# Feed-forward in groups of 1024 tokens with feature-major outputs, and attention two units ahead

**Profiler page.** One profiled execution on the slowest core, in us unless ns is written; L12 is line 12 of the kernel. 1 busy time (PEld: TensorE's weight loads), 2 busy tenths in 40 slices (PEclk: granted clock), 3 DMA queues, 4 the chain that ended last, 5 costly groups with the idle time before them and its releaser, 6 DMA issues.

```text
span 1606.0 us, 27587 instructions; the slowest of 8 cores (1582.2 to 1606.0 us)
## 1 busy us (share of the span) xinstructions
PE 1470.5 (92%) x7490; PEld 610.8 (38%) x7490; DVE 1001.7 (62%) x1806; ACT 778.2 (48%) x2442; POOL 762.6 (47%) x708
## 2 busy tenths in 40 slices
PE   3998785679976999999999999999999999999996
PEld 1444442224332443344333433343334333444442
DVE  3897664553665637863787368736873687357732
ACT  1222243444444545664566456645664566455641
POOL 2776643533543435543455345534553555354433
PEclk9999898889988999999999999999999999999998
DMA  9599869992699617951796169516961596157412
GB/s 207 153 201 196 180 165 188 219 193 42 148 221 207 145 51 195 241 142 36 187 251 155 25 191 259 146 33 186 253 155 37 172 251 171 34 160 204 116 23 80
DMA packets 234206, 249.79 MB, mean 156 GB/s; under 512 B 177220, under 2 KB 177477, under 8 KB 233928
## 3 DMA queue, kind: packets, MB, share of 16 engines
q1 hardware_dynamic: 224344, 217.86, 53.4%
q0 software_dynamic: 9712, 30.18, 12.6%
HBM read 202.06 MB, written 38.28 MB: 150 GB/s over the span
## 4 chain that ended last, share of the span: by engine, by line
PE 65%; DMA 6%; issue 4%; DVE 4%; POOL 4%; SPq 3%; ACT 1%; DVEq 0%; POOLq 0%; ACTq 0%
PE ps_f L875 21%; PE ps_f L847 15%; PE ps_f L856 15%; PE ps_m L909 7%; PE ps_s L817 4%; POOL p_sb L677 3%; DMA wgut<-wgu_i 2%; PE ps_m L893 2%; DVE negm L941 2%; SPq L755 1%; DMA xn_fm<-xn_tm 1%; PE ps_m L906 1%; SPq L760 1%; DMA dT_sb<-d_sb 1%; DMA scr_gu<-wgut 1%
## 5 line engine op out<-in xcount | busy, mean ns | idle before, releaser
L1027 ACT ACTIVATE p_sb<-ps_s,negm 128x256 bf16<-128x256 f32 x1024 | 475.5, 473 | 341.6 <-DVE negm L941 339.8
L677 POOL TENSOR_TENSOR p_sb<-p_sb,rl 128x1024 bf16<-128x1024 bf16 x256 | 479.1, 1892 | 18.7 <-POOL rl L671 0.6
L847 PE MATMUL ps_f<-xn_fm,wgut 128*128 128x512 bf16 x1536 | 377.1, 390 | 34.5 <-DMA wgut<-wgu_i 33.3
L941 DVE TENSOR_REDUCE negm<-ps_s 128x2 f32<-128x512 f32 x512 | 328.2, 683 | 78.1 <-PE ps_s L817 76.3
L856 PE MATMUL ps_f<-xn_fm,wgut 128*128 128x512 bf16 x1536 | 366.9, 382 | 6.0 <-DVE u_sb L970 5.5
L671 POOL TENSOR_TENSOR rl<-rz,lamc 128x8 f32<-128x8 f32 x128 | 26.6, 208 | 669.1 <-DVE rz L948 669.0
L1046 ACT ACTIVATE tnh<-ps_f,zbias 128x512 f32<-128x512 f32 x256 | 175.6, 686 | 219.2 <-PE ps_f L875 185.1
L875 PE MATMUL ps_f<-wdA,h_sb 128*128 128x512 bf16 x1024 | 232.1, 380 | 0.0
L856 PEld LDWEIGHTS ps_f<-xn_fm,wgut 128*128 128x128 bf16 x1536 | 150.3, 99 | 195.8 <-issue 22.7
L847 PEld LDWEIGHTS ps_f<-xn_fm,wgut 128*128 128x128 bf16 x1536 | 137.1, 99 | 219.5 <-issue 89.1
L970 DVE SCALAR_TENSOR_TENSOR u_sb<-tnh,ps_f 128x512 bf16<-128x512 f32 x192 | 130.6, 680 | 134.3 <-ACT tnh L1046 133.9
(11 more groups left out here) (85 smaller groups left out, 985.6 us busy)
## 6 DMA issues: line engine op xcount, KB each, us to landing
wgut<-scr_gu SPq DMA_DIRECT2D x168, 512.0 KB, 4.5
xw<-x_ffn SPq DMA_DIRECT2D x32, 512.0 KB, 5.7
out<-xw SPq DMA_DIRECT2D x32, 512.0 KB, 3.1
xc<-x_ffn SPq DMA_DIRECT2D x28, 512.0 KB, 5.2
wgut<-wgu_i POOLq DMA_DIRECT2D x24, 512.0 KB, 10.9
xa_f<-x_attn SPq DMA_DIRECT2D x17, 512.0 KB, 13.3
q_sb<-scr_q SPq DMA_DIRECT2D x68, 128.0 KB, 6.1
scr_q<-rst SPq DMA_DIRECT2D x8, 1024.0 KB, 13.1
```

The source lines that it names most:

```text
L677: e.tensor_tensor(p4, p4, rl[:, (u // 2) % 4, i:i + 4].unsqueeze(2).to_broadcast([128, 4, 256]), ALU.mult).then_inc(s_sc, 1)
L847: ins = e.matmul(ps_f[gate_use(i) % 3][:], wgut[i % NWB][:, k, :], xn_fm[grp % 2][:, k, :], start=(k == 0), stop=(k == 7))
L941: e.tensor_reduce(negm[:, u % 4, 2 * h:2 * h + 2], ps_s[(2 * u + h) % 3][:], AX.X, ALU.max, negate=True).then_inc(s_mx, 1)
L1027: ins = e.activation(p_sb[u % 4][:, h, p, :], ps_s[(2 * u + h) % 3][:, p, :], AF.Exp, bias=negm[:, u % 4, i:i + 1], scale=1.0, accum_out=z ...
```

**Starting point.**

| what | value |
|---|---|
| time, median of 3 runs | 1608.46 us (1601.75 to 1645.64) |
| profiled execution | 1607.56 us |
| its span, slowest core | 1606.0 us (cores: 1582.2 to 1606.0 us) |
| busy PE, DVE, ACT, POOL | 1470.5, 1001.7, 778.2, 762.6 us |
| matrix products: gate+up, down, output, scores, values | 744.0, 353.1, 124.7, 101.1, 41.2 us |
| DMA: loads of weight tiles from the scratch | 168 of 512 KB, 4.5 us each to landing |
| DMA: casts of weight tiles, main stage | 24 of 512 KB, 10.9 us each to landing |
| DMA share and rate, whole span | 66.5% of 16 engines, 156 GB/s |

**Task.**

```
xn = layernorm(x)                                    # x: 2 x 16384 x 1024, float32
q1, q2 = rope(xn @ Wq1), rope(xn @ Wq2)              # 16 heads of 64
k1, k2 = rope(xn @ Wk1), rope(xn @ Wk2); v = xn @ Wv # 2 heads of 64
# windows of 256 tokens, one every 128 tokens; lam is a clipped scalar
a = softmax(q1 k1^T / 8) v - lam * softmax(q2 k2^T / 8) v
s = concat_of_windows(a)[:, :L] @ Wout + bout
g = silu((silu(xn @ wg^T) * (xn @ wu^T)) @ wd^T)     # int32 weights / 127, hidden 3072
out = x + s * g
```

**Patch.** Feed-forward groups have 1024 tokens (4 groups of 64 steps, 48 and 16). Each gate/up tile is loaded once for two steps, one per half of 512 tokens; all 24 tiles are cast in group 0, two steps apart, stored, and read from the scratch in the three later groups. The down weights no longer stay in SBUF: they are cast to a scratch in the first stage and stream in, one tile of 128 features x 3072 for each of the 16 down steps of a group. Down and output products now have features on partitions and 512 tokens as columns, so the output bias is one value per partition, added by DVE with the gating, and the 64 bias matmuls go; the residual and the output have this layout in DRAM too. Down steps score two units of attention instead of one, so that the 256 units end with step 204 of 256. The output products of a group lie in its down steps; they and the products with v alternate between two PSUM banks instead of one. The normalised tokens have one buffer of 1024 instead of two of 512, refilled during the down steps. In the first stage the rope tables have a buffer per block instead of two, the order of chunks, tables and q weights is new, and 8 chunks of the feed-forward part are normalised instead of 4.

```diff
-TGRP = 512
-NGRP = QPC // TGRP
+HT = 512
+NH = QPC // HT
+NGRP = NH // 2
-NCK = ACH + 4
+NCK = ACH + 8
+ORDER = [*range(12), 17, 12, 13, 14, 15, 18, 19, 16, 20, 21, 22, 23, 24]
-NWB = 4
-NPRE = 16
+NWB = 3
+NWD = 3
-SPG = 32
+NM = 48
+ND = 16
+SPG = NM + ND
+UNITS = []
+for _s in range(NST):
+    _u = sum(map(len, UNITS))
+    UNITS.append(list(range(_u, min(_u + (2 if NM <= _s < SPG else 1), NU))))
+LN_AT = {SPG * g + 45 + 2 * c: 8 * g + c for g in range(NGRP - 1) for c in range(8)}
...
# first stage, GpSimd
-                        if pp >= 9 and pp % 3 == 2 and (pp - 9) // 3 < NDA // 2:
-                            i = 2 * ((pp - 9) // 3)
-                            e.dma_start(out=wdA[:, i:i + 2, :], ...).then_inc(s_wd, 16)
+                        if 10 <= pp < 34 and pp % 3 == 1:
+                            ct = (pp - 10) // 3
+                            e.dma_start(out=scr_wd[ct * 128:(ct + 1) * 128, :],
+                                        in_=wd_i[ct * 128:(ct + 1) * 128, :]).then_inc(s_pd[ct], 16)
-                        if pp >= 10 and pp % 3 == 1 and (pp - 10) // 3 < 24 - NPRE:
-                            m = NPRE + (pp - 10) // 3
-                            e.dma_start(out=scr_gu[m * 128:(m + 1) * 128, :], ...)
...
# main stage, GpSimd
+                    def cast_tile(w):
+                        e.wait_ge(s_up, 2 * (w - NWB) + 2)
+                        e.wait_ge(s_cs[w % NWB], 16 * ((w - NWB) // NWB + 1))
+                        e.dma_start(out=wgut[w % NWB][:].rearrange("p k n -> p (k n)"),
+                                    in_=wgu_i[w * 128:(w + 1) * 128, :]).then_inc(s_cv[w], 16)
+                        if s < NM and s % 2 == 0 and NWB <= s // 2 + 2 < 24:
+                            cast_tile(s // 2 + 2)
...
# main stage, SyncE
+                        if s < NM and s % 2 == 0:
+                            store_tile(s // 2)
+                        if is_m(s) and s % 2 == 0 and 24 <= m_index(s) // 2 + 2 < 24 * NGRP:
+                            load_tile(m_index(s) // 2 + 2)
+                        if NM < s <= NST and not is_m(s - 1) and d_index(s - 1) + NWD < ND * NGRP:
+                            load_down(d_index(s - 1) + NWD)
...
# main stage, TensorE
-                            ins = e.matmul(ps_f[down_use(dd) % 3][:], h_sb[:, k, tt * 128:(tt + 1) * 128],
-                                           wd_block(k)[:, half * 512:(half + 1) * 512], ...)
+                            ins = e.matmul(ps_f[down_use(dd) % 3][:], wd_sb[dd % NWD][:, k, :],
+                                           half_of(h_sb[:, k, :], hf), ...)
-                        e.matmul(ps_m[:], ones3[:], bias3[:, half * 512:(half + 1) * 512],
-                                 start=True, stop=False)
-                            ins = e.matmul(ps_m[:], a_sb[t % 3][:, k, :],
-                                           wout_sb[:, k, half * 512:(half + 1) * 512], ...)
+                            ins = e.matmul(ps_m[TURN["op", j] % 2][:], wout_sb[:, k, ct * 128:(ct + 1) * 128],
+                                           a_sb[hh % NA][:, k, :], ...)
+                    for s in range(NST):
+                        us = UNITS[s]
+                        if us:
+                            scores(us[0])
+                        if is_m(s):
+                            gate(m_index(s))
+                        else:
+                            down(d_index(s), 0)
+                        if len(us) == 2:
+                            scores(us[1])
+                        if is_m(s):
+                            up(m_index(s))
+                        else:
+                            down(d_index(s), 1)
+                        if s in OUT_AT:
+                            project_out(OUT_AT[s])
+                        if s in VALUE_AT:
+                            values(VALUE_AT[s])
```

More of the change, by code:

```diff
@@ L31 @@
 NTB = len(TB)
-NCK = ACH + 4
+NCK = ACH + 8
+ORDER = [*range(12), 17, 12, 13, 14, 15, 18, 19, 16, 20, 21, 22, 23, 24]
+SLOT = dict(zip(range(4, NCK), [2, 4, 6, 8, 10, 12, 14, 15, 17, 19, 20, 22, 23, 25, 26, 28, 29, 31, 32, 34, 35]))
+NEED = [max(ORDER.index(c) for c in range(t0 // 128, (t0 + tn) // 128)) + 1 for t0, tn in TB]
 NPS = 8
 NPP = 9 * NTB
-NDA = 16
-NWB = 4
-NPRE = 16
[L42 to L71, removed]
+NWB = 3
+NWD = 3
+STATS_AT = {SLOT[i] - 4: i for i in range(5, NCK)}
 SHIFT_AT = {p + 1: i for p, i in STATS_AT.items()}
-XT_AT = {chunk_slot(i): i for i in range(4, NCK)}
-LOADX_AT = {max(chunk_slot(i) - 8, 0): i for i in range(7, NCK)}
+XT_AT = {p: i for i, p in SLOT.items()}
+LOADX_AT = {max(SLOT[i] - 8, 0): i for i in range(7, NCK)}
 assert len(LOADX_AT) == NCK - 7
-SPG = 32
+NM = 48
+ND = 16
+SPG = NM + ND
 NST = SPG * NGRP
[L80 to L83, removed]
+NU = 256
+NJ = 8 * NH
+NEND = NST + 3
+NA = 3
+NG = 6
+NX = 4
+UNITS = []
+for _s in range(NST):
+    _u = sum(map(len, UNITS))
+    UNITS.append(list(range(_u, min(_u + (2 if NM <= _s < SPG else 1), NU))))
+assert sum(map(len, UNITS)) == NU
+STEP_OF = {u: s for s, us in enumerate(UNITS) for u in us}
 def _core_tables(qq):
@@ L93, in is_m, with recip_step, combine_step, value_step @@
 def is_m(s):
-    return s < NST and s % SPG < 24
+    return s < NST and s % SPG < NM
 def m_index(s):
-    return (s // SPG) * 24 + s % SPG
+    return (s // SPG) * NM + s % SPG
 def d_index(s):
-    return (s // SPG) * 8 + s % SPG - 24
+    return (s // SPG) * ND + s % SPG - NM
 def m_step(i):
-    return (i // 24) * SPG + i % 24
+    return (i // NM) * SPG + i % NM
 def d_step(dd):
[L110 to L129, removed]
+    return (dd // ND) * SPG + NM + dd % ND
+def recip_step(v):
+    return STEP_OF[2 * v + 1] + 1
+def combine_step(u):
+    r = recip_step(u // 2)
+    return r + 2 if u % 2 and not NM <= r + 1 <= SPG + 1 else r + 1
+def value_step(qd):
+    return combine_step(4 * qd + 3) + 2
+def by_step(f, n):
+    at = {}
+    for i in range(n):
+        at.setdefault(f(i), []).append(i)
+    return at
+RECIP_AT = by_step(recip_step, NU // 2)
+COMBINE_AT = by_step(combine_step, NU)
+VALUE_AT = {value_step(qd): qd for qd in range(NU // 4)}
+OUT_STEP = []
+for _j in range(NJ):
+    OUT_STEP.append(max(d_step(_j), value_step(8 * (_j // 8) + 7) + 1, OUT_STEP[-1] + 1 if _j else 0))
+OUT_AT = {s: j for j, s in enumerate(OUT_STEP)}
+assert len(VALUE_AT) == NU // 4 and max(OUT_STEP) < NST
+LN_AT = {SPG * g + 45 + 2 * c: 8 * g + c for g in range(NGRP - 1) for c in range(8)}
+SHARED = []
+for _s in range(NEND):
+    SHARED += [("op", OUT_AT[_s])] if _s in OUT_AT else []
+    SHARED += [("av", VALUE_AT[_s])] if _s in VALUE_AT else []
+TURN = {use: n for n, use in enumerate(SHARED)}
+Q_AT = {STEP_OF[16 * (b - 2) + 8] + 2: b for b in range(2, ACH)}
 def build_nc():
@@ L178, in build_nc @@
         s_kc = [mksem(f"s_kc{i}") for i in range(2)]
-        s_b3 = mksem("s_b3")
+        s_bc = mksem("s_bc")
         s_qs = [mksem(f"s_qs{i}") for i in range(NTB)]
[L181 to L184, removed]
+        s_cv = [mksem(f"s_cv{i}") for i in range(24)]
+        s_pd = [mksem(f"s_pd{i}") for i in range(8)]
         s_qb = [mksem(f"s_qb{i}") for i in range(2)]
@@ L380, in _ @@
                             load_x(LOADX_AT[pp])
[L381 to L387, removed]
+                        if pp in (4, 11, 17, 18):
+                            load_tab({4: 1, 11: 2, 17: 3, 18: 4}[pp])
                         if pp % 9 == 2 and pp >= 9:
@@ L444, in _ @@
                     for tb in range(NTB):
[L445 removed]
+                        e.wait_ge(s_axv, NEED[tb])
                         for p in range(9):
@@ L582, in build_nc @@
         s_cs = [mksem(f"s_cs{i}") for i in range(NWB)]
+        s_wd = [mksem(f"s_wd{i}") for i in range(NWD)]
         s_wo = mksem("s_wo")
         s_x = mksem("s_x")
-        s_xw = [mksem(f"s_xw{i}") for i in range(3)]
-        s_out = [mksem(f"s_out{i}") for i in range(3)]
+        s_xw = [mksem(f"s_xw{i}") for i in range(NX)]
+        s_out = [mksem(f"s_out{i}") for i in range(NX)]
         s_st = mksem("s_st")
@@ L592, in build_nc @@
         s_xe = mksem("s_xe")
-        s_xv = [mksem(f"s_xv{i}") for i in range(2)]
+        s_xv = mksem("s_xv")
         s_ga = mksem("s_ga")
@@ L615, in build_nc @@
             ps2 = lambda n, s, d: c2.enter_context(nc.psum_tensor(n, s, d))
-            wdB = sb2("wdB", [128, 24 - NDA, E], BF16)
+            wd_sb = [sb2(f"wd_sb{i}", [128, 24, 128], BF16) for i in range(NWD)]
             wout_sb = sb2("wout_sb", [128, 8, E], BF16)
[L618 to L621, removed]
+            xw = [sb2(f"xw{i}", [128, HT], F32) for i in range(NX)]
             xc = sb2("xc", [128, E], F32)
@@ L714, in _ @@
                                         ).then_inc(s_wo, 16)
-                        if s - 3 in LN_AT:
-                            rsqrt(LN_AT[s - 3])
-                        if s % 2 == 0 and 2 <= s < NU + 2:
-                            signs((s - 2) // 2)
-                            scale(s - 2)
```

(120 more changed lines are left out.)

330 lines of the change are left out of this document (124 added, 206 removed).

**Predicted.** The prediction took PE to bound the main stage and summed first stage 216, steady pace 1274, tail 8, group 0 losses 35 and down steps 5 to 1538 us. It forecast 1540 us, range 1505 to 1588 us.

**After the run.** New time over old: 0.9536, so faster.

The changed kernel takes 1533.4 us (median of 4 runs, 1528.0 to 1536.35), the kernel before, run beside it, 1610.3 us: ratio 0.9536, 95% interval 0.9483 to 0.9588. The medians are of all runs, the ratio of the runs in the fast state alone. The prediction was 1540 us, 1505 to 1588 us. The profiled execution took 1536.35 us; its slowest core spans 1534.8 us, its fastest 1497.3 us.

A forecast was written before the change was run, and what follows sets the result against it.

The forecast's parts named there:

- Where the kernel is bound: Main stage: PE bounds it; 97 us over its pace, mostly between 240 and 480 us, the rest in the tail.
- The bias products: Main stage: removing 64 products, 24.8 us busy, and 4.4 us of PSUM bank waits yields about 22 us.
- The rest of the pace: Steady groups: all other product counts and weight bytes stay, so the pace falls only about 22 us, to 1274 us.
- Two units in a step: Down steps: two attention units, the output product and a 768 KB weight load each add 5 us in all.
- Group 0's casts: Group 0: casts and stores spread over 48 steps; 35 us of stall and slow clock left of about 70.
- First stage and tail: Start and end: first stage 216 us with earlier tables and four more chunks; tail about 8 us over the pace.
- strongest counter-case: All 64 down steps: bound by DMA and softmax, each 1.5 us longer, group 0 still losing 70 us; about 1669 us.

**Why the prediction was right in sum, and where its terms were wrong.**

The kernel went from 1610.3 to 1533.4 us against 1540 us predicted. The main cause is that the tensor engine's steady pace fell from 162.3 us for 512 tokens to 312.4 us for 1024: 49 us for the 4096 tokens of a core. About 22 us of that are the 64 bias products that are gone; the rest has the size of what the layer norm of the next group cost in the gate/up steps, which it left. The second gain is the tail. The sum came out within 7 us by luck: in the profiled execution the steady pace was 24 us better than its term and the first stage 10 us better, and the down stage of group 0 with what it pushes on was about 39 us worse than its term, 32 us without work that only moved.

**Where the kernel is bound: right.** The prediction read the tensor engine as the bound, with excess over a steady pace at the start of the main stage and in the tail. After the change the engine has no idle time from 640 us to its last product.

**The bias products: right, 22 to 27 us.** The prediction took 22 us for the removal of 64 products of 3 rows and their waits; it had read 24.8 us busy and 4.4 us of waits and did not say why it counted 22 of these 29. With the products alone taken out of the kernel before, they gave 2.8 us a group, 22 us; put back alone into the changed kernel they cost 6.8 us in each steady down stage, 0.42 us each. A product with 3 rows of 128 in use, put between a down and an output product, costs about twice a full one: 24 full products follow each other in 5.19 us, 0.22 us each. The Trainium skill, TensorE: Matmul & The Clock Gate, section "Why this matters for your kernels", says that a single product with 32 rows takes as long as one with all 128; the trace agrees that nothing is saved, and shows about twice one product's time.

**The rest of the pace: the step that failed.** The prediction said that all else stays and that the steady pace yields the bias products' 22 us and no more, to 1274 us; it came to 1250 us. It had read "99% busy" as a floor. Inside a gate/up stage of 107.7 us the tensor engine was held up in small pieces, 1.7 us of which show as idle time. Two such pieces, 0.29 and 0.54 us, in the timeline of the kernel before (start, length, engine, line; idle time before and its releaser in brackets):

```profile
1324.14 0.68 DVE L988 BATCH_NORM_STATS2 bnb<-xc 128x6 f32<-128x512 f32 x1
...
1324.74 0.68 DVE L989 BATCH_NORM_STATS2 bnb<-xc 128x6 f32<-128x512 f32 x1
...
1325.85 0.63 DVE L970 SCALAR_TENSOR_TENSOR u_sb<-tnh,ps_f 128x512 bf16<-128x512 f32 x1
...
1328.94 0.68 ACT L1046 ACTIVATE tnh<-ps_f,zbias 128x512 f32<-128x512 f32 x1
...
1329.19 0.39 PE L817 MATMUL ps_s<-k_sb,q_sb 64*128 64x256 bf16 x4 [0.29 <-ACT p_sb L1027]
...
1329.51 1.90 PE L847 MATMUL ps_f<-xn_fm,wgut 128*128 128x512 bf16 x8
...
1330.94 0.16 DVE L1011 SCALAR_TENSOR_TENSOR abias<-mvb,rstd 128x1 f32<-128x1 f32 x1 [0.91 <-POOL rstd L665]
1331.12 0.69 DVE L970 SCALAR_TENSOR_TENSOR u_sb<-tnh,ps_f 128x512 bf16<-128x512 f32 x1
1331.26 1.24 ACT L1057 ACTIVATE xn_tm<-xc,abias,rstd 128x1024 bf16<-128x1024 f32 x1 [0.72 <-DVE abias L1011]
...
1331.95 1.24 PE L856 MATMUL ps_f<-xn_fm,wgut 128*128 128x512 bf16 x5 [0.54 <-DVE u_sb L970]
```

The layer norm of the next group stands in VectorE's queue ahead of the gating (L970) that frees a PSUM bank, so the bank comes late and the tensor engine waits for it: from the gate product (L847) to the up product (L856) it is 2.44 us here, and 1.74 us in the next step:

```profile
1334.84 1.90 PE L847 MATMUL ps_f<-xn_fm,wgut 128*128 128x512 bf16 x8
1336.58 1.89 PE L856 MATMUL ps_f<-xn_fm,wgut 128*128 128x512 bf16 x8
```

The Trainium skill, TensorE: Matmul & The Clock Gate, section "Architectural detail: the array is 16× 32×32, not 1× 128×128", calls the queues of ScalarE and VectorE strictly first in, first out; the trace agrees: the tanh that the gating needs (L1046) was done at 1329.62 us, but the gating starts at 1331.12 us, behind a small operation of the layer norm (L1011) that had waited 0.91 us. The prediction did not count that the change moves the layer norm to the down steps, which are longer (6.9 to 7.9 us against 3.9 us). Moved alone in the kernel before, it took the gate/up stage to 105.1 us with PE busy throughout, at a DMA share of 0.74 for 0.77, but cost 1.4 us in that kernel's down stage. The last group of the unchanged kernel before, which has no next group to normalise, takes the same 105.1 us. With the bias products out as well, the kernel before took 157.8 us a group and 1560.3 us in its profiled execution: three quarters of the gain in pace (4.5 of 6.1 us). The remaining 1.6 us a group are what the moved layer norm costs in that kernel's down stage, where the product with v waits for transposes: the stage takes 54.4 us with it and 52.9 us with the bias products out and the layer norm left in its old place. The gate/up stage of the one and the down stage of the other, 103.4 and 52.9 us, make 156.3 us, and the changed kernel takes 156.2 us for 512 tokens. So the two parts have the size of the whole gain in pace. The changed kernel carries the layer norm in its down steps without idle time on the tensor engine; whether its longer steps, its second PSUM bank or another part of its order makes that free was not separated.

**The shared tile is not the cause.** With each gate/up tile loaded twice, the changed kernel kept its gate/up stages of about 193 us, at DMA shares of 0.75 and 0.66 where it otherwise has 0.51 and 0.48.

**Two units in a step: the other step that failed.** The prediction added 5 us for it; the down stage of group 0 and what it pushes into the next stage (four output products) are 44.4 us over the pace, 37 us without the 7.4 us of work that moved there. It also took two units of attention for a feature of all down steps; only those 16 have them, and there PE waits 27.3 us for exponentials, which wait for one of four buffers, which the combination on VectorE frees late in its step. With the combination put first in these steps the stage became 13 us shorter and the kernel took 1517.0 us. The other 24 us are open; a wait of VectorE for transposes is seen in them.

**Group 0's casts: right by size, with another wait behind it.** 35 us of stall and slow clock were left for the gate/up stage of group 0, read from 33.3 us of waits for cast weight tiles; on the slowest core the stage is 37.9 us over a steady one. But the waits for cast tiles are gone. What the tensor engine waits for there is the DMA transposes of the attention weights, ahead of the product with v: 27.1 us on the slowest core, in three waits, the longest 15.6 us. The prediction did not name this wait, though the kernel before had 29.3 us of it. The stage takes 196.9 to 230.6 us on the 8 cores, while everything behind it agrees between the cores within about 1 us: the slowest core is the one that group 0 held up most, and the two fastest in this stage wait only about 2 us for transposes. That the transposes are late because the DMA engines are full is likely at a share of 0.98, but no run tested it.

**First stage and tail: close.** 216 us were expected ahead of the main stage and 8 us over the pace at the end; it came to 205.5 us, and to 4.8 us with the 7.4 us of attention counted that the last group no longer has. The tail is the second largest real gain, about 22 us: the kernel before ended with two products with v and four halves of output products in a row with waits between them, and 27.2 us over its pace.

The prediction's strongest counter-case, all 64 down steps bound by DMA and softmax, did not happen: steady down stages run at a DMA share of 0.92 without idle time on PE.

**What to carry to other kernels.**

A stage that is "99% busy" can still be well over its floor, here 4% (162.3 against 156.2 us): compare the time from start to start of the same products in a step with side work and in one without, before calling it a floor. Side work such as a layer norm is cheaper in steps in which the engine that it uses has slack, but look at what it delays in its new place: moved alone, it gave 2.6 us in one stage and cost 1.4 us in the other. Putting it behind the operation that frees a PSUM bank, in the same step, was not tried. When work is doubled up in a step, follow the ring of buffers once around and look where the in-order engine frees each buffer: with no softmax engine busy for more than 63% of the stage, the order alone was worth 13 us. And list every wait of a stage, not the largest row alone: when the waits for weight tiles went, the waits for transposes stayed.

**What the runs showed of the hardware.**

- A product of 3 rows by 512 columns between a down and an output product costs 0.42 us of PE time, about two full products (0.22 us each).
- A DMA share of 0.92, 236 GB/s on one of 8 working cores, did not delay PE in steady down stages of the changed kernel.
- Behind the gate/up stage of group 0, eight cores with the same program run alike to 1 us a stage; in it, at DMA shares of 0.93 to 1.00, they differ by 34 us. A core that took 197.3 us had a granted clock of 0.99, moved 193 GB/s and lost 2.2 us in waits for transposes, the one that took 230.6 us 0.91, 165 GB/s and 27.1 us.
- In that stage of the slowest core a DMA transpose took up to 25.9 us to landing (median 5.8 us), in a steady gate/up stage at most 5.4 us (median 3.8 us).
